# Weighing of expert results moved to TensorE, and a mixer's norms rearranged, in a two-layer kernel

### What is the reference?

```python
# expert layer 0 (64 experts) and expert layer 1 (32 experts), 4 choices for each token
topk_w = topk_w / topk_w.sum(-1, keepdims=True)
out = sum over the 4 choices k of topk_w[:, k, None] * expert_k(tokens) + shared expert
# the mixer: z is the normed x
y = y * silu(z)
return jnp.swapaxes(y, 1, 2)
...
x = x + _L0_xattn_ref(_layernorm(x, axis=-1), ctx_1024, ...)
x = x + _L0_ffn_ref(_layernorm(x, axis=-1), ...)
x = x + _L1_xattn_ref(ctx_1024, _layernorm(x, axis=-1), ...)
x = x + _L1_ffn_ref(_layernorm(x, axis=-1), ...)
```

### Which lines change?

The weights of a tile and choice become a diagonal 128x128 matrix, which ScalarE makes from the identity in the last eight steps of an expert layer. TensorE runs 100 warming products of 128x128, and then, tile by tile, four matmuls of diagonal matrix and result that add up in PSUM; VectorE adds the sum to `xr`. The results of the tiles are loaded in order, and each has its own semaphore. In layer 0 the statistics of each pair of tiles follow its addition; ScalarE takes SiLU of `xr` with scale 1/std and bias -mean/std, with no normed copy before it; GpSimd multiplies sequences 2 and 3 by the scan's output, VectorE 0 and 1. The mixer's addition, the statistics and the second norm go sequence by sequence, and of each pair of tiles VectorE scales one and ScalarE the other. The 30 warming products ahead of the mixer's transposes fall away. Declarations are left out below.

```diff
--- before.py
+++ after.py
...
@@ -81,7 +80,7 @@
 Q_BANK = 4
 TURN_BANKS = {0: 0, 1: 1, 3: 4}
 
-WARM = {"first loads": 6, "last sequence's norm": 10, "mixer's norm": 30, "layer 1's norm": 28,
+WARM = {"first loads": 6, "last sequence's norm": 10, "results": 100, "layer 1's norm": 28,
         "layer 1's tokens": 14}
 BC_BUFS = 3
 BC_BUF = (0, 1, 0, 1, 2, 0)
...
@@ -245,6 +245,12 @@
         yg = (hshT[:].rearrange("p j t -> p (j t)").rearrange("p (n k d) -> p n k d", n=4, k=TOPK),
               xb[:].rearrange("p n u d -> p (n u d)").rearrange("p (n k d) -> p n k d", n=4, k=TOPK))
 
+        diags = (onehot[:].rearrange("p a e -> p (a e)").rearrange("p (k a t) -> p k a t", k=TOPK // 2, a=TILES),
+                 prod[:].rearrange("p a e -> p (a e)").rearrange("p (k a t) -> p k a t", k=TOPK // 2, a=TILES))
+
+        def diag(k, a):
+            return diags[k // 2][:, k % 2, a, :]
+
         def results(a):
             return yg[a // 4][:, a % 4]
 
...
@@ -431,8 +439,8 @@
                     sp.wait_ge(y_stored[k], 32 * ((moe.before + moe.steps) // STORES))
                 by_choice = moe.results.rearrange("(k a p) d -> p k a d", p=P, a=TILES)
 
-                for a in (0, 1, 2, 3, 6, 7, 4, 5):
-                    sp.dma_start(results(a), by_choice[:, :, a, :]).then_inc(results_loaded[a // 2], 16)
+                for a in range(TILES):
+                    sp.dma_start(results(a), by_choice[:, :, a, :]).then_inc(results_loaded[a], 16)
 
             def weights0(s, k):
                 sp.dma_start(ew[:, k, :], t["experts0_w"][bass.ds(s, 1)].rearrange("a p f -> (a p) f")
@@ -454,10 +462,7 @@
             if stop >= 4:
                 for a in range(0, TILES, 2):
 
-                    if a < DVE_TILES:
-                        sp.wait_ge(moe1.combined, a + 2)
-                    else:
-                        sp.wait_ge(moe1.late_combined, a + 2 - DVE_TILES)
+                    sp.wait_ge(combined, moe1.tiles_before + a + 2)
                     sp.dma_start(dst_tokens(out)[:, a:a + 2, :], xr[:, a:a + 2, :]).then_inc(out_stored, 16)
                 sp.wait_ge(out_stored, 16 * TILES // 2)
             else:
...
@@ -622,27 +626,21 @@
                     for s in range(moe.steps):
                         store(s)
 
-            def combine(moe):
-
-                for k in range(TOPK):
-                    for a in range(DVE_TILES, TILES):
-                        pool.wait_ge(moe.scaled, k * (TILES - DVE_TILES) + a - DVE_TILES + 1)
-                        ins = nc.gpsimd.tensor_tensor(xr[:, a, :], xr[:, a, :], results(a)[:, k, :], ALU.add)
-                        if k < TOPK - 1:
-                            steps.mark(ins)
-                        else:
-                            ins.then_inc(moe.late_combined, 1)
-                    if k < TOPK - 1:
-                        steps.settle()
+            def gate(b):
+
+                pool.wait_ge(z_ready, 2 * b + 2)
+                z = xn[:, 2 * b:2 * b + 2, :]
+                nc.gpsimd.tensor_tensor(z, y_ssm[:, :, b * SEQ:(b + 1) * SEQ], z, ALU.mult).then_inc(z_gated_late, 1)
 
             if stop >= 2:
                 shared_h(moe0)
                 expert_tokens(moe0)
-                combine(moe0)
+            if stop >= 3:
+                for b in (2, 3):
+                    gate(b)
             if stop >= 4:
                 shared_h(moe1)
                 expert_tokens(moe1)
-                combine(moe1)
 
 
         @block.tensor
@@ -682,7 +680,12 @@
                             pe.wait_ge(xin_copied, 4)
                         for a in range(4):
                             tile = 4 * h + a
-                            pe.wait_ge(ln_out, TILES * n + tile + 1)
+                            if n < 3:
+                                pe.wait_ge(ln_out, TILES * n + tile + 1)
+                            elif tile % 2 == 0:
+                                pe.wait_ge(ln_out, TILES * 2 + tile // 2 + 1)
+                            else:
+                                pe.wait_ge(ln_out_late, tile // 2 + 1)
                             ins = nc.tensor.transpose(bank[first_bank + 2 * c + h][:, a * P:(a + 1) * P],
                                                       xn[:, tile, c * P:(c + 1) * P], ident[:])
                         ins.then_inc(lnT_done, 1)
@@ -969,6 +972,17 @@
                 steps(moe.steps // AHEAD - 1, False, True)
                 down(moe.steps - 1, AHEAD - 1, False)
 
+            def weigh_results(moe):
+
+                keep_warm(bank[0], WARM["results"])
+                pe.wait_ge(diag_set, moe.turn)
+                for a in range(TILES):
+                    pe.wait_ge(results_loaded[a], 16 if moe is moe0 else 32)
+                    for k in range(TOPK):
+                        ins = mm(bank[a][:, 0:D], diag(k, a), results(a)[:, k, :],
+                                 start=(k == 0), stop=(k == TOPK - 1))
+                    ins.then_inc(weighed, 1)
+
             def feed_forward(moe, n):
                 turn_norm(n)
                 route(moe, 4 * min(n, 2))
@@ -984,16 +998,17 @@
                     rows_of_slots(moe)
                     keep_warm(bank[0], WARM["layer 1's tokens"])
                 experts(moe)
+                weigh_results(moe)
 
             if stop >= 2:
                 feed_forward(moe0, 1)
             if stop >= 3:
 
-                pe.wait_ge(results_loaded[2], 32)
-                keep_warm(bank[7], WARM["mixer's norm"])
-
                 for b in range(BATCH):
-                    pe.wait_ge(z_gated, b + 1)
+                    if b < 2:
+                        pe.wait_ge(z_gated, b + 1)
+                    else:
+                        pe.wait_ge(z_gated_late, b - 1)
                     for lc in range(2):
                         for c in range(IC):
                             ins = nc.tensor.transpose(bank[b][:, lc * D + c * P:lc * D + (c + 1) * P],
@@ -1157,7 +1172,6 @@
                     norm_std(2, TILES - 2)
                     norm_copy(n, (1,))
                 else:
-                    norm_std(4)
                     norm_copy(n)
                 for k in range(2 * SC):
                     act.wait_ge(moe.sh_gu_done, k + 1)
@@ -1230,28 +1244,34 @@
                             silu(m * AHEAD + k, k % 2)
                             if moe is moe1:
                                 next_loads(m * AHEAD + k, k)
+                act.wait_ge(wts_ready, moe.turn)
                 for s in range(moe.steps - AHEAD, moe.steps):
                     if s < moe.steps - 1:
                         copy_turned(s + 1, (s + 1) % 2)
                     silu(s, s % 2)
+
+                    for k in range(TOPK):
+                        a = s % AHEAD
+                        ins = run(diag(k, a), ident[:], ACT.Copy, scale=wts[:, k, a:a + 1])
+                    if s == moe.steps - 1:
+                        ins.then_inc(diag_set, 1)
                     if moe is moe1 and s < moe.steps - AHEAD + 2:
                         next_weights(s, s % AHEAD)
-
-                act.wait_ge(moe.sh_y_added, 4)
-                for k in range(TOPK):
-                    for a in range(DVE_TILES, TILES):
-                        if k == 0:
-                            act.wait_ge(results_loaded[a // 2], 64 if moe is moe1 else 32)
-                        run(results(a)[:, k, :], results(a)[:, k, :], ACT.Copy, scale=wts[:, k, a:a + 1]
-                            ).then_inc(moe.scaled, 1)
 
             if stop >= 2:
                 feed_forward(moe0, 1)
             if stop >= 3:
                 norm_std(3)
+                act.wait_ge(z_shift, 1)
+                for a in range(TILES):
+                    run(xn[:, a, :], xr[:, a, :], ACT.Silu, scale=rstd[:, a:a + 1], bias=shift[:, a:a + 1]
+                        ).then_inc(z_ready, 1)
                 for b in range(BATCH):
-                    act.wait_ge(ln_out, TILES * 2 + 2 * b + 2)
-                    run(xn[:, 2 * b:2 * b + 2, :], xn[:, 2 * b:2 * b + 2, :], ACT.Silu).then_inc(z_ready, 1)
+                    norm_std(4 + b, 2 * b, 2 * b + 2)
+                    act.wait_ge(ln_shift, b + 1)
+                    a = 2 * b + 1
+                    run(xn[:, a, :], xr[:, a, :], ACT.Identity, scale=rstd[:, a:a + 1], bias=shift[:, a:a + 1]
+                        ).then_inc(ln_out_late, 1)
             if stop >= 4:
                 feed_forward(moe1, 3)
 
@@ -1466,14 +1486,29 @@
             dve.wait_ge(o_taken, BATCH + 1)
 
 
+            def pair_moments(first):
+                for a in (first, first + 1):
+                    steps.mark(v.bn_stats(stats[:, a, :], xr[:, a, :]))
+                steps.settle()
+                for a in (first, first + 1):
+                    steps.mark(v.bn_aggr(moments[:, a, :], stats[:, a, :]))
+
+            def pair_variance(first):
+                steps.settle()
+                v.tensor_copy(stats[:, first:first + 2, 0], moments[:, first:first + 2, 1]).then_inc(ln_var, 1)
+
```

(91 more changed lines are left out.)

### What does the profiler show before the change?

The page is one execution under the profiler, slowest core; times in us unless marked ns, Lnnn a source line. Parts: engine busy times, 40 slices in busy tenths (PEclk is TensorE's granted clock), DMA queues, the critical chain, the costliest instruction groups (busy, mean ns, idle before and its releaser), DMA issues.

```text
span 676.7 us, 10088 instructions
## 1 busy us (share of the span) xinstructions
PE 568.8 (84%) x3128; PEld 452.1 (67%) x3128; DVE 392.1 (58%) x906; ACT 344.6 (51%) x804; POOL 351.1 (52%) x272
## 2 busy tenths in 40 slices
PE   7998999999999999978999977048899189999900
PEld 5965777778777777656458976048448189999900
DVE  4832256877978799996863424198758113333335
ACT  5855698998999899972332322024231032333301
POOL 1000003777768688871467777430188616666633
PEclk9999899999999999978999999558899779999965
DMA  8869900113213113104613982340047469999244
GB/s 306 277 230 330 351 1 1 62 63 98 90 62 121 65 62 125 63 0 149 286 32 98 331 323 76 133 152 1 0 147 229 154 207 313 333 332 327 77 148 163
DMA packets 67418, 106.93 MB, mean 158 GB/s; under 512 B 8464, under 2 KB 55976, under 8 KB 67120
## 3 DMA queue, kind: packets, MB, share of 16 engines
q1 hardware_dynamic: 44848, 75.32, 33.3%
q10 hardware_dynamic: 14848, 15.47, 7.6%
q0 software_dynamic: 7680, 15.62, 7.2%
HBM read 80.16 MB, written 31.59 MB: 165 GB/s over the span
## 4 chain that ended last, share of the span: by engine, by line


## 5 line engine op out<-in xcount | busy, mean ns | idle before, releaser
L584 POOL DMA_INDIRECT results_dram<-yb,row_put x96 | 95.1, 991 | 57.7 <-issue 36.0
L932 PE MATMUL bank<-xbT,ew 128*96 128x128 f32 (+1 forms) x768 | 94.2, 277 | 0.3 <-ACT xbT L1014 0.3
L543 POOL TENSOR_TENSOR y_ssm<-y_ssm,weighted 128x1024 f32<-128x1024 f32 x32 | 75.6, 2365 | 34.9 <-DVE weighted L1366 34.7
L932 PEld LDWEIGHTS bank<-xbT,ew 128*96 128x96 f32 (+1 forms) x768 | 89.2, 175 | 1.0 <-issue 0.9
L1014 ACT ACTIVATE xbT<-bank 128x512 f32<-128x512 f32 x48 | 28.6, 597 | 108.2 <-PE bank L917 81.6
L1360 DVE TENSOR_TENSOR_SCAN bank<-bank,drive 128x512 f32<-128x512 f32 x64 | 78.5, 1227 | 2.1 <-POOL drive L524 0.5
L524 POOL TENSOR_TENSOR drive<-du_sb,b_bc 128x1024 f32<-128x1024 f32 x32 | 75.6, 2364 | 2.9 <-DMA c_bc<-bc_dram 2.9
L1014 ACT ACTIVATE probs<-probs,negmax 128x256 f32<-128x256 f32 x128 | 63.4, 502 | 7.9 <-DVE negmax L1339 7.8
L755 PE MATMUL bank<-vo_w,attT 128*128 128x256 f32 x256 | 62.5, 388 | 1.2 <-ACT attT L1014 0.7
L747 PE MATMUL bank<-ctxT,qT 128*128 128x256 f32 (+1 forms) x256 | 62.1, 386 | 0.0
L803 PE MATMUL bank<-probsT,ctxN_cur 128*128 128x512 f32 x128 | 60.8, 597 | 1.3 <-ACT probsT L1014 1.3
(11 more groups left out here) (173 smaller groups left out, 961.4 us busy)
## 6 DMA issues: line engine op xcount, KB each, us to landing
ew<-in_experts_w SPq DMA_DIRECT2D x16, 768.0 KB
b_bc<-bc_dram SPq DMA_DIRECT2D x16, 512.0 KB, 3.5
c_bc<-bc_dram SPq DMA_DIRECT2D x16, 512.0 KB, 4.8
slots_dram<-zeros SPq DMA_DIRECT2D x4, 2048.0 KB, 17.0
xb<-slots_dram ACTq DMA_DIRECT2D x32, 256.0 KB
ew<-in_experts_gu SPq DMA_DIRECT2D x40, 192.0 KB
fold_w<-in_fold_w SPq DMA_DIRECT2D x8, 640.0 KB, 6.4
ew<-in_experts_gu ACTq DMA_DIRECT2D x24, 192.0 KB
```

The source lines that it names most:

```text
L543: nc.gpsimd.tensor_tensor(y_ssm[:, c, :], y_ssm[:, c, :], weighted[:, c, :], ALU.add).then_inc(y_added, 1)
L584: nc.gpsimd.indirect_dma_start(out=moe.results, out_offset=bass.IndirectOffsetOnAxis(ap=row_put[:, 2 * s + u:2 * s + u + 1], axis=0), in_= ...
L932: ins = mm(bank[2 + parity][0:hidden, (w * 2 + u) * P:(w * 2 + u + 1) * P], ew[:, k, o:o + hidden], xbT[:, parity, c, u * P:(u + 1) * P], ...
```

### What were the times without the change?

| | before |
|---|---|
| time, median of 3 runs | 678.91 us (677.6 to 680.04) |
| profiled execution, its own time | 678.5 us |
| its span in the trace | 676.7 us |
| granted TensorE clock, mean over the span | 0.929 |
| TensorE matmuls busy | 568.8 us (84%) |
| VectorE busy | 392.1 us (58%) |
| ScalarE busy | 344.6 us (51%) |
| GpSimd busy | 351.1 us (52%) |

### What was expected?

TensorE's program order, warming then weighing behind each layer's last expert products, was taken as the bound. Layer 1's 8.4 us and layer 0's 1 to 3 summed to +9 to +11: 688.5 us, range 683 to 693.

### Faster or slower?

| | before | after |
|---|---|---|
| median of 4 runs | 679.47 us (677.6 to 680.41) | 689.62 us (689.32 to 691.29) |
| span of the profiled execution | 676.7 us | 689.3 us |
| TensorE matmuls busy | 568.8 us (84%) | 634.6 us (92%) |
| granted TensorE clock, mean | 0.929 | 0.965 |

What follows compares the result with a forecast made beforehand.

Steps and rivals of the forecast that it cites:

- Price of the warming and the weighing: TensorE in both layers: 200 warming records take about 22 us; 32 weighing matmuls, 64 records at 0.22 us, take 14.1 us.
- Layer 1's end: From last products at 644.6 us: 22 warming, 14.1 weighing, 0.5 addition, 3.9 store, ending at 685.1 against 676.7, 8.4 later.
- the last store: End of layer 1, behind the last addition: the store closes the span and takes 3.9 us, as before.
- Layer 0's weighing: Products end at 420.7 us, weighing near 456.8; statistics and square root follow near 458.7 instead of 456.58.
- Layer 0's norms: SiLU, gates, mixer additions and norm about as long as before; router's products start 1 to 3 us after 472.4.

### Why was the prediction right, and which of its steps missed?

The prediction was 688.5 us, slower, by 100 warming products that keep TensorE past the landing of the results. The time was 689.62 us against 679.47, and that is the cause: with the 100 products taken out, and nothing else changed, the kernel took 677.85 us, 0.999 times the kernel before (0.9968 to 1.0012); with them cut to the length of the wait it took 676.25 us. The loss of about 10 us is the length of the warming and not the weighing on TensorE, nor its clock.

**Price of the warming and the weighing: right.** A float32 matmul leaves two records here, so 100 products were priced as 200 records, 22 us; the chain of waits after shows 22.33. The 32 weighing matmuls were put at 14.1 us and took 13.83, or 0.432 us each. The Trainium skill, FP8 and Floating Point Precision, section TensorE Precision Notes, says that true float32 takes four passes through the array; an estimate by that page, 4 x 256 columns with one column in each cycle of 2.4 GHz, is 0.427 us, and the trace agrees. Whoever counts products and not records arrives at half the price, and then the warming would seem to fit into the wait.

**Layer 1's end: right in mechanism, 1.4 us too long.** Last products to the end was forecast to grow by 8.4 us and grew from 32.13 to 39.16, by 7.0. The term that was mis-sized is the last store: the prediction kept the 3.9 us of before, but behind the last addition (686.33 + 0.42) only 2.55 us were left. Before, the stores of the last two pairs went out together when VectorE ended at 672.77; after, only the last pair's is still to go. With the old weighing kept and the norms alone rearranged, 3.9 us were left again.

**Layer 0's weighing: right.** With 22 us of warming and 14 us of weighing behind the last products, the square root was forecast 2.1 us later behind them than before, and came 37.99 us behind them instead of 35.85. The prediction also said that TensorE has nothing to do from the last products on before the change; in layer 0 that was misread, as 30 warming products (60 records, 448.43 to 457.94 us) ran there, but no term of the sum rests on it.

**Layer 0's norms: missed.** The prediction took the stretch of SiLU, gates, additions and norm as about as long as before; from the square root to layer 1's router it grew from 15.79 to 18.41 us. The rearranged norms alone, with the old weighing, took 17.41 there and made the kernel 0.3% slower (1.0012 to 1.0048); the old norms with the new weighing took 16.29. The chain that ended last shows the path in the changed kernel:

```profile
461.84 3.06 ACT xn L1029 x6
464.98 2.50 POOL xn L633 x2
468.63 8.29 PE bank L657 x56
```

Six of the SiLU, then GpSimd's two gates, and then the 28 warming products ahead of layer 1's norm (L657) lead to the router. Eight SiLU of one tile each take 4.04 us on ScalarE, where four of two tiles took 2.30; a gate takes 1.2 us on GpSimd and 0.69 on VectorE. So the 28 products begin 8.2 us behind the square root, before 7.3. They also run in part at half clock and take 8.50 us, before 6.51, and end at 476.9, 0.5 us behind the last normed tile (16.2 us behind the square root, before 15.1). Windows of the changed kernel, with the granted clock in the third column from the right:

```profile
463.70:468.20 4.50, 3.89 (x15) 2.83 (x16) 3.90 (x9) 3.76 (x7) 2.49 (x2) 0.50 0.01 4
468.30:471.00 2.70, 2.70 (x15) 2.70 (x14) 2.56 (x11) 0.79 (x2) 0.00 (x0) 0.50 0.00 0
471.00:476.70 5.70, 5.70 (x45) 5.70 (x45) 4.27 (x20) 2.17 (x5) 0.00 (x0) 0.84 0.00 0
```

The clock stands at its lower level in the first two, after 5.3 us without a matmul ahead of the gated transposes. How the 2.6 us divide, the same norms without the 100 products show. In that kernel the 28 products took less:

```profile
463.97 6.93 PE L657 MATMUL bank<-ident 128*128 128x128 f32 x56
470.74 2.00 PE L689 MATMUL bank<-ident,xn 128*128 128x128 f32 x16
473.17 5.09 PE L846 MATMUL bank<-route_w,xnT 128*128 128x33 f32 x32 [0.44 <-ACT xnT L1028]
```

They ended at 470.9 us, 1.0 us ahead of the last normed tile, and the chain that ended last runs through the norm on VectorE and ScalarE and not through them. From the square root (455.75) to the router it took 17.42 us, as with the old weighing. With the shorter warming the 28 products took 8.05 us and the stretch 17.96. So about 1.6 of the 2.6 us come with the rearranged norms by themselves, and about 1.0 with the 28 products, which reached further than the norm in the changed kernel's execution (they took 6.93 to 8.50 us in the four kernels with these norms).

The two misses went opposite ways: 1.4 us too many in layer 1, and in layer 0 1 to 3 us forecast where 4.8 came. That the total came closer than its terms is luck.

**What the warming is worth.** The strongest case against taking it out, that all the weighing would then run at half clock for 28 us, did not happen. Without it the weighing began at half clock (granted 0.50 in its first window), went on at the full clock (1.00), and took 15.73 us in layer 1 and 15.8 in layer 0 instead of 13.83. So 22.3 us on the engine's own queue saved 1.9 us in each layer. The wait that it had to bridge, from the last products to the first weighing in the run without warming, was 10.1 us in layer 1 and 16.6 us in layer 0: the warming was 12.2 and 5.7 us longer than that. The Trainium skill, TensorE: Matmul & The Clock Gate, section What's actually happening, says that the ramp costs under 1% of a typical span; two times 1.9 us of 677.85 are 0.6%, and for these two ramps the run without warming agrees.

### What carries over to other kernels?

Work that keeps an engine's clock up stands in that engine's program order, so what follows it starts at its end, whenever its data came: price it in the records that it leaves (two for each float32 product here), and let it end no later than the landing that it bridges. Where the chain of waits shows only such work ahead of the useful matmuls, and no load, it is too long. Here a part of it or none was better than all of it: 50 products in layer 1 and 76 in layer 0 gave 676.25 us, none 677.85, 100 in both 689.62. Whether the shorter warming is better than none is not shown: the intervals of the two, 0.9932 to 0.9979 and 0.9968 to 1.0012 of the kernel before, overlap.

### What did the runs show of the hardware?

The cost of a low clock was smaller than feared: 1.9 us in each weighing. Not expected was that the granted clock fell while the matmul column, the first behind the length of the window, stood full. Windows of the kernel without the warming, around layer 1's router:

```profile
470.00:472.00 2.00, 2.00 (x21) 1.90 (x19) 1.04 (x5) 1.45 (x4) 0.00 (x0) 1.00 0.00 0
472.00:474.00 2.00, 1.56 (x14) 1.35 (x13) 0.00 (x0) 2.00 (x4) 0.00 (x0) 1.00 0.00 0
474.00:476.00 2.00, 2.00 (x17) 2.00 (x16) 0.00 (x0) 0.00 (x1) 0.00 (x0) 0.82 0.03 8
476.00:478.00 2.00, 2.00 (x11) 2.00 (x10) 0.00 (x0) 0.00 (x0) 0.00 (x0) 0.50 0.00 0
...
482.00:484.00 2.00, 2.00 (x5) 0.76 (x4) 1.90 (x8) 0.22 (x1) 0.00 (x0) 0.98 0.00 0
```

From 473.2 us on TensorE ran the router's products, of 33 columns each, and the clock stood at its lower level from 476 until about 482, under the shared expert's matmuls. The router's products took 5.09 us there, against 3.66 before and 3.73 after, where the clock stayed at 1.00. So these products by themselves do not bring it down, and what does stays open. It fell here too in the three other kernels (with the old norms and the new weighing it was 0.50 from 479.6 to 483.6 us), and in the kernels before and after it fell some 10 us later, behind a gap in TensorE's work (0.52 from 486 to 488 us before, 0.59 from 490 to 494 after). As each of the six has such a fall in the stretch from the router to the last products, its length, 171.2 to 172.9 us, does not tell what a fall costs.
